# Two attentions: softmax denominators by TensorE products with constant blocks, a quarter of the copies on another engine, a second turning bank

## The diff under test

`ones` holds, for each of the four head groups, 8 columns of ones and 32 of zeros, as `v` holds values. A product of it with the turned exponentials puts each head's sum over the keys on the 8 partitions of that head, beside the weighed values; VectorE takes the reciprocal from PSUM and multiplies. The sums by `accum_out`, their reciprocal, the widened copy, its transpose and ScalarE's copy of it are gone. The products of a sequence now begin with one product with a zero row that starts the accumulation for both halves. ScalarE copies every fourth turned unit. In the second group of a stage odd units are turned into `side`, which is free there. In the second attention TensorE runs one `keep_warm` product (16-bit, 512 columns) ahead of each turning, into the bank to be turned into. Projection out, residual and norm move one step earlier.

```diff
@@ -173,7 +173,7 @@
     UNITS = G * 4
     SCORES = 4
     LAST = UNITS * NG
-    LATER = 12
+    LATER = 11
     TURNED = 8
     with ExitStack() as stack:
         s = Scope(nc, stack, "ca" if causal else "xa", phases)
@@ -188,10 +188,9 @@
         probs = s.sb("probs", [128, 2, 4, kn])
         probsT = s.sb("probsT", [kn, TURNED, 4 * T])
         neg_max = s.sb("neg_max", [128, SCORES, 4])
-        total = s.sb("total", [128, 2, 4, HG])
-        inverse = s.sb("inverse", [128, 4, HG])
+        ones = s.sb("ones", [kn, HG * (Q + HD)])
+        zero_row = s.sb("zero_row", [1, 2 * T], BF16)
         out_bias = s.sb("out_bias", [1, D])
-        wide = s.sb("wide", [128, H, HD])
         scale = s.sb("scale", [128, T])
         oT = s.sb("oT", [128, T])
         r = s.sb("r", [128, G, D])
...
@@ -273,6 +270,24 @@
 
             for group in needs:
                 group.wait(engine)
+
+        FREE_SIDE = UNITS * (NG - 1)
+
+        by_scalar = lambda n: n % 4 == 3
+        scalar_copies = lambda n: (n + 1) // 4
+
+        def wait_copied(engine, n):
+
+            after(engine, copied, n + 1 - scalar_copies(n))
+            after(engine, scalar_copied, scalar_copies(n))
+
+        def turn_bank(n):
+
+            return side if n >= FREE_SIDE and n % 2 else pT
+
+        def turned_there_last(n):
+
+            return n - 2 if n >= FREE_SIDE + 2 else FREE_SIDE - 1 if n == FREE_SIDE + 1 else n - 1
 
         def full_slot(g, i):
 
@@ -364,29 +379,32 @@
 
                 def turn(n):
 
+                    wait_copied(pe, turned_there_last(n))
+                    if not causal:
+                        keep_warm(nc, const, turn_bank(n)[:].rearrange("p (h t) -> p h t", h=HG), 1)
                     pe.wait_ge(exped, n + 1)
-                    after(pe, copied, n)
                     for hg in range(HG):
-                        last = nc.tensor.transpose(pT[0:kn, T * hg:T * hg + T], probs[:, n % 2, hg, :], const["ident"][:])
+                        last = nc.tensor.transpose(turn_bank(n)[0:kn, T * hg:T * hg + T], probs[:, n % 2, hg, :], const["ident"][:])
                     last.then_inc(turned, 1)
 
                 def weigh_values(at, hg):
 
                     g, b = at // G, at % G
                     if hg == 0:
-                        pe.wait_ge(copied, 4 * at + 4)
+                        wait_copied(pe, 4 * at + 3)
                         after(pe, resid, at - 1)
+                    if hg == 0:
+                        nc.tensor.matmul(sums[:, at % 2, 0:2 * T], zero_row[:, 0:128], zero_row[:], start=True, stop=False)
                     for j in range(4):
                         n = 4 * at + j
-                        last = nc.tensor.matmul(sums[Q * j:Q * j + Q, at % 2, 0:T], v[:, g % 2, b, j, Q * hg:Q * hg + Q],
-                                                probsT[:, n % TURNED, T * hg:T * hg + T], start=hg == 0, stop=hg == HG - 1)
+                        nc.tensor.matmul(sums[Q * j:Q * j + Q, at % 2, 0:T], v[:, g % 2, b, j, Q * hg:Q * hg + Q],
+                                         probsT[:, n % TURNED, T * hg:T * hg + T], start=False, stop=False)
+                    for j in range(4):
+                        n = 4 * at + j
+                        last = nc.tensor.matmul(sums[Q * j:Q * j + Q, at % 2, T:2 * T], ones[:, Q * hg:Q * hg + Q],
+                                                probsT[:, n % TURNED, T * hg:T * hg + T], start=False, stop=hg == HG - 1)
                     if hg == HG - 1:
                         last.then_inc(summed, 1)
-
-                def turn_inverses(at):
-
-                    pe.wait_ge(widened, at + 1)
-                    nc.tensor.transpose(sums[:, at % 2, T:2 * T], wide[:].rearrange("p h e -> p (h e)"), const["ident"][:]).then_inc(scaled, 1)
 
                 def project_out(at):
 
@@ -406,14 +424,13 @@
                         score_pair(t + 2)
                     if 0 <= t - 5 < LAST:
                         weigh_values((t - 5) // 4, (t - 5) % 4)
-                        if (t - 5) % 4 == 3:
-                            turn_inverses((t - 5) // 4)
                     if g + 1 < NG and u in at_step:
                         project(g + 1, (g + 1) % 2, at_step[u])
-                    if t % 4 == 3 and 11 <= t < LAST + 11:
+                    if t % 4 == 2 and 10 <= t < LAST + 10:
                         project_out(t // 4 - 2)
 
                 ready(pe)
+                pe.wait_ge(ones_ok, 6)
                 if narrow:
                     pe.wait_ge(narrow.done, 2)
                 nc.tensor.matmul(scores[0:1, SCORES - 1, 0:D], w["bv"][:], w["wo"][:], start=True, stop=True).then_inc(out_bias_ps, 1)
@@ -449,31 +466,30 @@
 
                 def exps(g, u):
 
-                    b, j, n = u // 4, u % 4, UNITS * g + u
+                    n = UNITS * g + u
                     act.wait_ge(maxed, n + 1)
                     after(act, turned, n - 1)
-                    if j == 0:
-                        after(act, inverted, G * g + b - 1)
                     for hg in range(HG):
                         last = nc.scalar.activation(probs[:, u % 2, hg, :], scores[:, n % SCORES, kn * hg:kn * hg + kn], ACT.Exp,
-                                                    bias=neg_max[:, n % SCORES, hg:hg + 1], accum_out=total[:, b % 2, j, hg:hg + 1])
+                                                    bias=neg_max[:, n % SCORES, hg:hg + 1])
                     last.then_inc(exped, 1)
 
-                def copy_scale(at):
-
-                    act.wait_ge(scaled, at + 1)
-                    after(act, normed, at)
-                    nc.scalar.copy(scale[:], sums[:, at % 2, T:2 * T]).then_inc(scale_ok, 1)
+                def copy_turned(n):
+
+                    act.wait_ge(turned, n + 1)
+                    after(act, summed, (n - TURNED) // 4 + 1)
+                    nc.scalar.copy(probsT[:, n % TURNED, :], turn_bank(n)[0:kn, :]).then_inc(scalar_copied, 1)
 
                 def step(t):
 
                     g, u = t // UNITS, t % UNITS
                     if g + 1 < NG and u - 1 in at_step:
                         evict(g + 1, (g + 1) % 2, at_step[u - 1])
-                    if t % 4 == 1 and 9 <= t < LAST + 9:
-                        copy_scale(t // 4 - 2)
                     if t < LAST:
                         exps(g, u)
+                    if 0 <= t - 1 < LAST and by_scalar(t - 1):
+                        copy_turned(t - 1)
+                    if t < LAST:
                         if u % 2 == 1 and t // 2 < split.chunks:
                             split.high(act, t // 2)
 
@@ -528,20 +544,13 @@
 
                     dve.wait_ge(turned, n + 1)
                     after(dve, summed, (n - TURNED) // 4 + 1)
-                    nc.vector.tensor_copy(probsT[:, n % TURNED, :], pT[0:kn, :]).then_inc(copied, 1)
-
-                def invert(at):
-
-                    dve.wait_ge(exped, 4 * at + 4)
-                    after(dve, widened, at)
-                    nc.vector.reciprocal(inverse[:], total[:, at % 2]).then_inc(inverted, 1)
-                    dve.wait_ge(inverted, at + 1)
-                    after(dve, scaled, at)
-                    nc.vector.tensor_copy(wide[:], inverse[:].rearrange("p j h -> p (j h)").unsqueeze(2).to_broadcast([128, H, HD])).then_inc(widened, 1)
+                    nc.vector.tensor_copy(probsT[:, n % TURNED, :], turn_bank(n)[0:kn, :]).then_inc(copied, 1)
 
                 def normalise(at, slot):
 
                     dve.wait_ge(summed, at + 1)
+                    after(dve, normed, at)
+                    nc.vector.reciprocal(scale[:], sums[:, slot, T:2 * T]).then_inc(scale_ok, 1)
                     dve.wait_ge(scale_ok, at + 1)
                     after(dve, y_done, at)
                     nc.vector.tensor_tensor(oT[:], sums[:, slot, 0:T], scale[:], ALU.mult).then_inc(normed, 1)
@@ -566,23 +575,21 @@
                     g, u = t // UNITS, t % UNITS
                     if t + 1 < LAST:
                         maxima(t + 1)
-                    if 0 <= t - 1 < LAST:
+                    if 0 <= t - 1 < LAST and not by_scalar(t - 1):
                         copy_turned(t - 1)
                     if g + 1 < NG and u - 1 in at_step:
                         evict_k(g + 1, (g + 1) % 2, at_step[u - 1])
-                    if t % 4 == 1 and 5 <= t < LAST + 5:
-                        invert(t // 4 - 1)
-                    if t % 4 == 2 and 10 <= t < LAST + 10:
+                    if t % 4 == 1 and 9 <= t < LAST + 9:
                         normalise(t // 4 - 2, t // 4 % 2)
-                    if t % 4 == 0 and 12 <= t < LAST + 12:
-                        if x_loaded is not None and t == 12:
+                    if t % 4 == 3 and 11 <= t < LAST + 11:
+                        if x_loaded is not None and t == 11:
                             dve.wait_ge(x_loaded, 16)
-                        add_x(t // 4 - 3, (t // 4 - 3) % G)
-                    if u == 9 and g >= 1:
```

(19 more changed lines are left out.)

## What the kernel has to compute

```python
logits = jnp.einsum('bhqd,bhkd->bhqk', query, key_) / jnp.sqrt(8)
# first attention: + (-slope[h] * |i - j|), and -inf where j > i
attn = jax.nn.softmax(logits, axis=-1)       # 128 keys (causal), or 77 keys of the context
out = jnp.einsum('bhqk,bhkd->bhqd', attn, value)
x = _layernorm(x + out.transpose(0, 2, 1, 3).reshape(b, l, 128) @ Wo + bo)
```

## The kernel as it stood

| | before |
|---|---|
| median of 3 runs | 767.02 us |
| the profiled execution's own time | 766.39 us |
| its span (slowest core) | 764.6 us |
| spans of the 8 cores | 759.9 to 764.6 us |
| TensorE busy | 563.5 us (74%) |
| VectorE busy | 564.3 us (74%) |
| ScalarE busy | 414.9 us (54%) |
| GpSimd busy | 392.9 us (51%) |
| mean granted TensorE clock | 0.845 |

### Profiler output for the unedited kernel

The page is one execution under the profiler, slowest core; times in us unless marked ns, Lnnn a source line. Parts: engine busy times, 40 slices in busy tenths (PEclk is TensorE's granted clock), DMA queues, the critical chain, the costliest instruction groups (busy, mean ns, idle before and its releaser), DMA issues. The chain is left out here.

```text
span 764.6 us, 11374 instructions; the slowest of 8 cores (759.9 to 764.6 us)
## 1 busy us (share of the span) xinstructions
PE 563.5 (74%) x3499; PEld 360.5 (47%) x3499; DVE 564.3 (74%) x1034; ACT 414.9 (54%) x1217; POOL 392.9 (51%) x338
## 2 busy tenths in 40 slices
PE   3688766449895767787877879584756789969895
PEld 1245444225563334465555556453543445535563
DVE  2777945656787048999999999989948465747986
ACT  1488822127463567767676776653412677517452
POOL 3455412204353257889787787768616460403452
PEclk9899957759998878999999889997986685559998
DMA  7750000000000083370716436152000000000000
GB/s 172 208 168 2 2 19 15 1 0 1 1 2 1 28 210 91 144 200 25 220 34 189 103 119 165 58 134 87 1 0 17 1 1 2 1 0 1 2 15 15
DMA packets 20183, 46.98 MB, mean 61 GB/s; under 512 B 6318, under 2 KB 9471, under 8 KB 19354
## 3 DMA queue, kind: packets, MB, share of 16 engines
q1 hardware_dynamic: 20122, 46.25, 21.3%
HBM read 45.46 MB, written 0.79 MB: 60 GB/s over the span
## 5 line engine op out<-in xcount | busy, mean ns | idle before, releaser
L1896 DVE TENSOR_TENSOR_SCAN ss_state_ps<-ss_decay_ps,ss_push 128x512 f32<-128x512 f32 x128 | 150.9, 1218 | 19.9 <-ACT ss_decay_ps L1774 11.3
L2022 POOL TENSOR_TENSOR ss_push<-ss_b_all,ss_drive 128x1024 f32<-128x1024 f32 x64 | 150.5, 2353 | 21.4 <-DVE ss_drive L1494 20.7
L1774 ACT ACTIVATE ss_decay_ps<-ss_delta,ss_neg_a 128x254 f32<-128x254 f32 x256 | 107.7, 463 | 45.8 <-DVE ss_state_ps L1896 42.7
L1907 DVE TENSOR_TENSOR ss_part<-ss_state_ps,ss_c_all 128x1024 f32<-128x1024 f32 x64 | 78.3, 1224 | 2.2
L1585 PE MATMUL ss_y_ps<-ss_folded_part,w_first_ident 128*128 128x256 f32 x128 | 46.2, 446 | 42.2 <-POOL ss_folded_part L2034 42.1
L1589 PE MATMUL ss_y_ps<-ss_part,w_first_ident 128*128 128x256 f32 x256 | 73.7, 416 | 0.0
L2034 POOL TENSOR_TENSOR ss_folded_part<-ss_part 128x256 f32<-128x256 f32 x64 | 46.8, 731 | 48.3 <-DVE ss_part L1907 48.3
L1589 PEld LDWEIGHTS ss_y_ps<-ss_part,w_first_ident 128*128 128x128 f32 x256 | 54.1, 211 | 9.1
L1355 POOL TENSOR_TENSOR em_hid_low<-em_hid,em_hid_high 128x512 f16<-128x512 f32 x24 | 27.7, 1159 | 52.4 <-ACT em_hid_high L1118 51.8
L458 ACT ACTIVATE ca_probs<-ca_scores,ca_neg_max 128x128 f32<-128x128 f32 x128 | 45.6, 402 | 8.4 <-DVE ca_neg_max L524 8.4
L1355 POOL TENSOR_TENSOR gm_hid_low<-gm_hid,gm_hid_high 128x512 f16<-128x512 f32 x24 | 28.0, 1166 | 42.9 <-ACT gm_hid_high L1118 42.4
(11 more groups left out here) (417 smaller groups left out, 1565.2 us busy)
## 6 DMA issues: line engine op xcount, KB each, us to landing
ss_b_all<-bc_dram SPq DMA_DIRECT2D x32, 512.0 KB, 11.0
ss_c_all<-bc_dram SPq DMA_DIRECT2D x32, 512.0 KB, 11.6
w_moe_d_gate<-d_gate SPq DMA_DIRECT2D x1, 1024.0 KB
w_moe_d_up<-d_up SPq DMA_DIRECT2D x1, 1024.0 KB
w_moe_d_down<-d_down SPq DMA_DIRECT2D x1, 1024.0 KB
w_moe_e_gate<-e_gate SPq DMA_DIRECT2D x1, 1024.0 KB, 5.6
w_moe_e_up<-e_up SPq DMA_DIRECT2D x1, 1024.0 KB, 8.6
w_moe_e_down<-e_down SPq DMA_DIRECT2D x1, 1024.0 KB, 10.9
```

The costliest lines, as they stand in the source:

```text
L1774: last = nc.scalar.activation(seq(decay_at(n)[:, i, :]), seq(delta[:, slot, h, :]), ACT.Exp, scale=neg_a[:, h, CH * c + i:CH * c + i + 1])
L1896: nc.vector.tensor_tensor_scan(flat(state_ps[:, n % SLOTS]), flat(decay_at(n)), flat(push_all[:, n % PUSHES]), 0.0, ALU.mult, ALU.add).the ...
L1907: nc.vector.tensor_tensor(part[:, first:first + 2], state_ps[:], rows, ALU.mult).then_inc(weighted, 1)
L2022: nc.gpsimd.tensor_tensor(push_all[:, first:first + 2], rows, drive[:, slot].unsqueeze(2).to_broadcast([128, 2, CH, N]), ALU.mult).then_in ...
```

## A guess before measuring

It took TensorE at clock 0.50 to set the second attention's pace, and ScalarE and VectorE to be nearly full in the causal one. Gains of 3, 9 and 1 us: 767 minus 13 is 754 us, 8 times in 10 within 742 to 771.

## Timing with the edit

The kernel now needs 2.8% less time.

The changed kernel takes 745.52 us (median of 4 runs, 744.23 to 760.81) against 766.97 us: ratio 0.9715, 95% interval 0.9693 to 0.9737. It is faster by 2.9%, about 21.5 us. In some executions of any of these kernels the cores of one die or of both show a lower granted clock and the time is longer (760.81 us here); the medians count them, the ratios and their intervals do not.

What follows compares the result with a forecast made beforehand.

Steps and rivals of the forecast that it cites:

- The filler keeps the clock up: Second attention: one 16-bit filler of 512 columns before each unit's turning was expected to keep TensorE's clock up.
- The second attention: Second attention's units: each goes from 2.2 to about 1.8 us with the clock up; over 22 units 9 us gained.
- The sum: Whole kernel: gains of 3 us, 9 us and 1 us, 13 us in all, taking 767 to 754 us.
- The drains: Drains of both attention stages: one step less at each, 1 us gained in all.
- The first attention: Causal attention's units: 3 us gained, mostly where exponentials held up the turning, with TensorE full again.
- TensorE's term: Each attention stage: 128 added narrow products on TensorE, 7 us at the full clock, 0.2 us a unit.
- ScalarE's relief: Each attention stage: 128 accumulator reads removed from ScalarE, 0.08 to 0.1 us saved each, some 12 us a stage.
- The other side: Second attention: clock stays at 0.50, sums and filler cost 17 us against 4 us gained elsewhere, 780 us; no separate chance given.
- the two terms that hang on the clock: Second attention's units, 9 us gained, and the drains of both attention stages, 1 us gained in all.

## Afterwards

### Why the prediction was right, and where it was not

The main cause of the gain of 21.5 us (767.0 to 745.5 us, 2.9%) is TensorE's clock in the second attention. There it had been granted 0.50 (1.2 GHz) from 635 us on, over the last 32 us of the units and the drain, with TensorE up to 9.7 of 10 us busy; after the change it is 1.00 (2.4 GHz) through the second group. Over the whole stretch from the first to the last exponential the mean granted clock of core 0 went from 0.64 to 0.97 and the stretch (median of the cores) from 72.5 to 59.5 us; in the drain behind it they went from 0.50 to 0.85 and from 15.3 to 12.1 us. A single 16-bit filler product a unit, added to the kernel before with nothing else, gave the full clock and 62.1 us: about 10 of the 13 us are the clock. The rest is the other parts of the change: at nearly the same clock (0.94 to 0.97 and 0.91 to 0.94) the stretch took 62.1 us in the kernel before with the filler and 56.4 us in the changed kernel without it.

**"The filler keeps the clock up": right that the clock comes, wrong that the filler is what the changed kernel needs for it.** A filler does give the clock in the units where nothing else does, as the kernel before with it shows; as the account of this change the step failed. The changed kernel without the filler has 1.00 in its second group too and takes 742.3 us; its units are 3.1 us shorter. The new way to the denominators is enough there: with that alone (no filler, one bank, all copies on VectorE) the clock was 0.91 to 0.97 over the stretch, the stretch was 58.4 us and the kernel took 753.8 us, 0.9775 of before. That the clock would have come without the part on which the forecast had set it is luck for the forecast.

Why the new denominators hold the clock stays open. Three things came with them, besides the steps behind them that run one step earlier. First, the 128 accumulator reads on ScalarE and the widening, the transpose and the copy of the inverses are gone, and with them most of TensorE's wait for exponentials: 17.4 us in that stage before, 1.2 us after, 2.5 us with the denominators alone. Second, the products with ones load TensorE. With them and the filler left out of the changed kernel (the denominators then being ones) the clock was 1.00 until about 633 us on core 0 and the stretch took 55.8 us, but then the clock fell to 0.50 and the drain took 15.0 us instead of 11.7: most of the units do without the products, the end of the stage does not. The same kind of load added to the kernel before, by weighing twice in the second group, left the clock at 0.50 and the kernel took 773.0 us (1.0057 of before on that chip); it began only at 641.8 us, when the clock was lost already. Third, each sequence begins with a 16-bit product with a zero row, 8 a stage and 0.28 us each; every fast kernel without a filler has it, and it was never left out. Nor does TensorE's waiting by itself tell the runs apart (core 0 each): with the denominators alone it waited 2.5 us for exponentials and 14.3 us for copies at the single bank and kept the clock through nearly all of the units, without the products with ones it waited 2.2 and 6.8 us and lost it 9 us before the last exponential.

**The second attention: 9 us forecast, 13.0 measured.** The sum took 0.4 us for 22 units. The stage gained 0.4 us on the average of all 32 units: on core 0 the clock had been below 1.00 earlier too (0.50 from 595 us, 0.83 from 615 us and 0.75 from 625 us), and the other parts of the change counted there.

**The drains: 1 us forecast, 6.5 measured, 3.3 and 3.2 us.** They were priced as one step less. The step is worth little: where the changed kernel lost the clock in the second drain it took 15.0 us (products with ones and filler left out) and 16.8 us (the denominators alone), against 15.3 us before. The clock is what counts: in the second drain it was 0.50 before and 0.84 to 0.85 after, in the first 0.50 (0.62 and 0.63 on two cores) before and 0.76 to 0.91 after. This is the largest term that was mis-sized. The filler has no part in it: alone in the kernel before it left the second drain at 0.50 and 16.0 us.

**The first attention: 3 us forecast for its units, 2.4 measured.** TensorE and VectorE fill up, as forecast, to 10.00 and 9.51 of 10 us. But TensorE's term was half of what it is: the products with ones were priced at 7 us a stage, 0.2 us a unit, and took 12.9 us, 0.40 us a unit. The 208 records from which the price was taken are 104 products, two records each, and were read as 208 products. That the 3 us came near all the same is luck. ScalarE's relief was forecast at some 12 us a stage and is 0.36 us a unit, 11.5 us. On VectorE the new reciprocal, which the forecast did not price, takes 0.945 us eight times, as much as the small reciprocal and the widening (0.24 and 0.67 us) that went. Only the shared copies gave VectorE room: with all copies put back on it this stretch took 67.6 us instead of 65.0, as long as before the change (67.4 us), so ScalarE's relief alone gave nothing here.

**The second bank** was not in the sum; without it the kernel took 748.3 us, some 3 us more.

**The other side** was the clock staying at 0.50 and the added work then costing time, 780 us. It did not come about. Part of what it would have cost is seen with the doubled weighing: at 0.50, added TensorE work in 16 units lengthened stretch and drain by 2.7 and 2.6 us.

The time, 745.5 us, lies in the range of 742 to 771 us and 8.5 us below the forecast of 754: the two terms that hang on the clock, 4 us too small in the second attention's units and 5.5 us in the drains, make up that difference. Of the outcomes the forecast had given the largest chance, 0.50, to a time within 2% of before; faster by over 2%, as it came, had 0.40.

### What to carry to other kernels

Where an engine chain runs at the low clock, price first what brings the clock back, over the units and the drain behind them, and then every product, copy and read by itself. Try a filler alone, and try the change without it: here each gave the clock in the units, only the change without it gave it in the drain, and on top of the change the filler cost 3 us. Count a group's records against the instructions of the source before scaling its time: here one product stood as two. Price a reciprocal by its elements, not like a copy.

### What the runs showed of the hardware

TensorE's busy share in the records does not say which clock it gets. With the weighing doubled it was busy 10.00 of 10 us in two slices in a row at 0.50; with the filler alone 8.80 to 8.97 of 10 us at 1.00, and in the changed kernel without a filler 10.00 of 10 us at 1.00. The recorded time itself hangs on the clock: the same turning stands as 0.60 us at 1.00 and as 1.06 us at 0.50. The Trainium skill, in "TensorE: Matmul & The Clock Gate", section "What's actually happening", says that a hardware monitor sets the clock by how busy the engine has been of late, with the low clock as the default. Read with the records' busy time, that rule would have given the doubled weighing the full clock; the measurement decides here: busy time as recorded does not predict the clock.

A VectorE reciprocal costs far more an element than a multiplication: 945 ns for 128x128 from PSUM, where the multiplication of the same size behind it took 292 ns; a reciprocal of 128x16, from SBUF, took 238 ns. An estimate from the two, which takes both sources to cost the same: 112 more elements a partition are 707 ns, 6.3 ns each. The Trainium skill, "VectorE: DVE Perf Modes", section "First, the fixed hardware budget", says that the reciprocal is an iterative divide with a repeat count of 8; the trace agrees in that it took 3.2 times as long as the multiplication (945 against 292 ns).

ScalarE's read of an accumulator is recorded as 193 to 302 ns but adds 0.09 us to each activation of 128x77 (1.21 against 0.85 us for the four of one unit): in the trace it overlaps the next activation.
